# The begin of the last expert FFN: two token tiles scattered earlier, without the wait for the second norm, and fewer matmuls of ones

## The edit

On GpSimd the scatters of tiles 0 and 1 of the first step are issued ahead of the third unit's product (where before only the wait for `index` stood), those of tiles 2 and 3 right behind the fourth unit's product, and thus ahead of the second step's `inverse_std`. Before, tiles 0 and 1 followed the fourth unit, and tiles 2 and 3 followed `inverse_std` and the wait for `x_done` of the second step; that wait is gone for this layer. On TensorE the matmuls of ones go from 20 to 8 ahead of the second step's turn, and from 18 to 4 behind its logits. On VectorE the addition `hot`, which `ranks3` waits for, comes ahead of the fourth unit's maximum.

```diff
--- before.py
+++ after.py
@@ -794,7 +794,7 @@
 
         for l in LAYERS:
             s = sems[l]
-            if l not in (LAYERS[0], "f2", "a3"):
+            if l not in (LAYERS[0], "f2", "a3", "f3"):
                 pool.wait_ge(common["x_done"], s["steps before"] * TPI)
             if l == "a0":
                 pool.memset(ones_r[:, :].bitcast(F32), 1.0).then_inc(aug_ready, 1)
@@ -813,8 +813,6 @@
                 experts2()
                 continue
             if l == "f3":
-                for t in range(2, TPI):
-                    sort(0, t)
                 experts3()
                 break
             def add_next(b):
@@ -847,7 +845,8 @@
                         if i == STEPS - 1 and u == 1:
                             pool.wait_ge(sems["f3"]["gap"], 1)
                         if i == STEPS - 1 and u == 2:
-                            pool.wait_ge(*of("index", 1))
+                            for t in range(2):
+                                sort(0, t)
                         pool.wait_ge(*W(s, "rec", i, 4, u + 1))
                         h = OWN3 if u == 3 else 0
                         if not h:
@@ -862,7 +861,7 @@
                         for n in range(3):
                             lower_part(l, n)
                     else:
-                        for t in range(2):
+                        for t in range(2, TPI):
                             sort(0, t)
 
             if l == "a0":
@@ -2027,10 +2026,10 @@
                 ins.then_inc(s["y_full"], 1)
 
             pe.wait_ge(*of("index", 1))
-            stay_busy(20, 0)
+            stay_busy(8, 0)
             turn_x(s, 1)
             logits3(1)
-            stay_busy(18, 0)
+            stay_busy(4, 0)
             choose(0)
             for n in range(2):
                 turn_slot(n)
@@ -2572,11 +2571,12 @@
             for i in range(STEPS):
                 more = i + 1 < STEPS
                 for u in range(4):
+                    if not more and u == 2:
+                        hot(0, "f3")
                     if u < 3 and (i, u) not in ((1, 0), (0, 1)):
                         maximum(i, u + 1)
                     if not more and u == 2:
                         parts(0, "f3")
-                        hot(0, "f3")
                     if (i, u) == (0, 0):
                         second_half(between)
                     else:
```

## What the kernel has to compute

```python
def _L3_ffn_ref(x, Wgate, bgate, W1, b1, W2, b2, Wg, bg, Wl, bl, W3, b3):
    gout = x @ Wgate + bgate                        # 8 logits per token
    topv, topi = jax.lax.top_k(gout, 2)
    topw = jax.nn.softmax(topv, axis=-1)
    combine = jnp.sum(jax.nn.one_hot(topi, 8, dtype=x.dtype) * topw[..., None], axis=-2)
    z = (jnp.einsum('bsh,ehf->bsef', x, W1) + b1) * (jnp.einsum('bsh,ehf->bsef', x, W2) + b2)
    g = jnp.einsum('bsef,efg->bseg', z, Wg) + bg
    o = g * jax.nn.sigmoid(g) * (jnp.einsum('bsef,efg->bseg', z, Wl) + bl)
    y = jnp.einsum('bsef,efh->bseh', o, W3) + b3
    return jnp.einsum('bse,bseh->bsh', combine, y)

x = _layernorm(x + _L3_attn_ref(x, ...))            # 8 heads, softmax over 256 keys
x = _layernorm(x + _L3_ffn_ref(x, ...))
```

## Baseline

| what | value |
|---|---|
| time, median of 3 runs | 699.09 us (695.18 to 699.81) |
| the profiled execution's own time | 696.95 us |
| its span on the slowest core (core 1) | 695.0 us |
| spans of the 8 cores | 687.0 to 695.0 us |
| PE / DVE / ACT / POOL busy, share of the span | 83% / 53% / 49% / 33% |
| PE busy in the last 12 of 40 slices (tenths) | 8 8 9 9 9 9 9 9 9 9 6 0 |

### Profiler output for the unedited kernel

How to read it: one execution, slowest core, us unless ns; L and a number is a source line. 1 busy time by engine, 2 the same in 40 slices (tenths; PEclk the granted TensorE clock), 3 DMA queues, 4 the chain that set the end, 5 groups by cost and what they waited for, 6 DMA issues and landing times. The chain is left out here.

```text
span 695.0 us, 11918 instructions; the slowest of 8 cores (687.0 to 695.0 us)
## 1 busy us (share of the span) xinstructions
PE 579.0 (83%) x3878; PEld 436.3 (63%) x3878; DVE 370.2 (53%) x883; ACT 340.3 (49%) x708; POOL 231.6 (33%) x229
## 2 busy tenths in 40 slices
PE   4899988999979998777689988767766899999960
PEld 3566644787856654345359988554544688999850
DVE  4887754415168873225753334494899344333422
ACT  3487767536258765264216755326332044444420
POOL 4055653010010000134134042445977606324023
PEclk9899989999999997899869999879887899999985
DMA  2132150000000000900021321870000201211011
GB/s 70 47 93 49 29 127 1 1 1 0 1 2 3 2 2 2 265 11 1 5 83 54 89 55 35 241 217 1 1 5 9 79 9 43 62 47 36 23 42 38
DMA packets 45946, 32.67 MB, mean 47 GB/s; under 512 B 5889, under 2 KB 43570, under 8 KB 45890
## 3 DMA queue, kind: packets, MB, share of 16 engines
q1 hardware_dynamic: 43842, 27.73, 14.7%
q0 software_dynamic: 2048, 4.20, 2.0%
HBM read 23.26 MB, written 8.52 MB: 46 GB/s over the span
## 5 line engine op out<-in xcount | busy, mean ns | idle before, releaser
L2162 DVE TENSOR_REDUCE neg_max<-banks 128x4 f32<-128x1024 f32 x64 | 78.3, 1223 | 26.3 <-PE banks L1377 17.8
L939 ACT ACTIVATE early<-banks 128x1024 f32<-128x1024 f32 x64 | 64.9, 1013 | 5.8 <-PE banks L1401 5.3
L1365 PE MATMUL banks<-xT,aug 128*128 128x256 f32 x192 | 55.2, 416 | 2.8 <-DVE early L2139 1.5
L730 POOL DMA_INDIRECT sorted<-xres,aw x32 | 35.3, 1103 | 51.1 <-DVE aw L2429 26.2
L1886 PE MATMUL banks<-mid,ident 128*128 128x256 f32 x128 | 37.8, 461 | 7.2 <-ACT mid L1229 7.2
L692 POOL TENSOR_TENSOR rstd<-mv,epsc 128x4 f32<-128x4 f32 x12 | 2.4, 201 | 122.6 <-DVE mv L2110 122.6
L1545 PE MATMUL banks<-early_r,w_upper 128*128 128x512 f32 x128 | 41.6, 399 | 0.1
L1365 PEld LDWEIGHTS banks<-xT,aug 128*128 128x128 f32 x192 | 35.5, 204 | 9.8 <-DVE early L2139 2.2
L1377 PE MATMUL banks<-k_p,q_p 64*128 64x256 f32 (+1 forms) x256 | 34.3, 346 | 7.3 <-DVE neg_max L2162 5.1
L1401 PE MATMUL banks<-q_p,k_p 64*128 64x256 f32 (+1 forms) x256 | 31.9, 327 | 9.8 <-ACT early L939 7.2
L1886 PEld LDWEIGHTS banks<-mid,ident 128*128 128x128 f32 x128 | 29.6, 237 | 15.4 <-ACT mid L1229 9.8
(11 more groups left out here) (286 smaller groups left out, 1518.2 us busy)
## 6 DMA issues: line engine op xcount, KB each, us to landing
early<-in_L_ffn_h_wT SPq DMA_DIRECT2D x8, 256.0 KB, 3.0
early<-in_L_ffn_W SPq DMA_DIRECT2D x2, 1024.0 KB
early<-in_L_ffn_Wg SPq DMA_DIRECT2D x2, 1024.0 KB
early<-in_L_ffn_Wl SPq DMA_DIRECT2D x2, 1024.0 KB
sorted<-max SPq DMA_DIRECT2D x2, 960.0 KB, 8.7
uppers<-sorted SPq DMA_DIRECT2D x6, 320.0 KB, 4.3
result<-wl_place SPq DMA_DIRECT2D x30, 64.0 KB
aug<-sorted SPq DMA_DIRECT2D x6, 320.0 KB, 3.8
```

The source lines that it names most:

```text
L730: pool.indirect_dma_start(sorted3[i][:, :], bass.IndirectOffsetOnAxis(index[:, i, k, t:t + 1], 0), xres[:, i * TPI + t, :], None).then_inc ...
L939: act.activation(pT[g % 2][:, 4 * pair:4 * pair + 4, :], banks[:, 0:2, :].rearrange("p b (k q) -> p (b k) q", k=2), ACT.Exp, scale=float(H ...
L1365: ins = pe.matmul(bk[:, j_ * S:(j_ + 1) * S], aug[:, j_, col, :], xT[:, o:o + S], start=True, stop=True)
L2162: dve.tensor_reduce(neg_max[:, g % 2, :, 2 * pair:2 * pair + 2].rearrange("p q b -> p b q"), banks[:, 2:4, :].rearrange("p b (q n) -> p b ...
```

## Measured

The edit cost 0.57% of the run time.

The changed kernel took 701.90 us (median of 20 runs) against 699.12 us of the kernel before (20 runs); the ratio is 1.0057, 95% interval 1.0036 to 1.0078, so it is slower by about 4.0 us (0.0057 x 699.1; the interval is 2.5 to 5.5 us, and the two medians differ by 2.8). The ratios compare undisturbed runs alone; runs in which the cores of one die showed a lower granted clock (731.40 us, for one) are left out. The profiled execution took 701.93 us, with a span of 700.0 us on the slowest core, now core 6. Cores enter the stage at different times (the index of the first step is written between 510.9 and 523.4 us of the span), so stages are compared from the end of that write. All numbers of this table are in us, the median of the eight cores of one profiled execution.

The account below looks back on a forecast made before the run. Bound: a chain over GpSimd, VectorE and TensorE on the slowest core, then TensorE's expert loop, passing first-slot shifts on almost one for one. 699.1 + 1.3 (first slot) + 0.5 (clock), given as 700.8 us; range 696.2 to 704.5.

Parts of the forecast that it names:

- TensorE's clock: TensorE ahead of the experts: eight ones may not raise the initially low clock before the experts start, about +0.5 us.
- A clock that stays low over the first slots: Last FFN: clock low over three slots while engines exclude each other at every product, 707 us; slower by over 1%: 0.06.
- The sooner scatters do not carry the first slot: GpSimd: four scatters leave the place behind the second half's norm; slot data some microseconds sooner, alone bringing the first slot forward.
- The scatters push GpSimd's products into VectorE's work: Third and fourth units: 4.9 us of scatters and about 2 of VectorE's work; last product near 540, not 532.9 us.
- The prediction's other case, in which the engines barely collide: GpSimd and VectorE at the products: little collision, choice ends near 550, time 696.5 us; no chance of its own given.
- The second norm's rstd ends at 23.6 us instead of 18: Second half's norm: aggregates near 545.5, two to four scatters still ahead on GpSimd; rstd near 548 instead of 542.5 us.
- The rstd's 5.5 us become 2.6 at the routing choice: Second step, after turn and logits: routing choice ends near 555 us instead of 552.4.
- First slot later by 1.3 us: VectorE, behind the routing choice: the first slot's remainder moves from 554.0 to about 555.3 us, +1.3 us.
- The fewer ones only fill waiting: TensorE ahead of the second step's turn and behind its logits: the fewer matmuls of ones merely fill waiting time.

## Afterwards

### Why the prediction was right, and where one of its terms was not

The forecast was 700.8 us, slower by 1.7 us and within 1%; measured were 701.9 us and a ratio of 1.0057 (1.0036 to 1.0078), about 4.0 us. The direction was right, and the time lies in the range. The size came out at less than half, and below the interval of 2.5 to 5.5 us. The term that was mis-sized is TensorE's clock: it was set at 0.5 us and is about 2.5 us. Two errors offset each other in part, as the first slot was put at +1.3 us and its median moved by 0.56; so the total is nearer than its terms. A clock that stays low over the first slots was the forecast's own way to a loss of over 1%; it came, at a smaller price. (The terms as stated add up to 700.9, not 700.8.)

The main cause of the measured loss is TensorE's clock over the first slots of the last FFN: 2.45 of the 3.7 us that the median core loses from the index on. The changed kernel starts them at a granted clock of 0.50 (1.2 GHz) and holds it for about 10 us, where the kernel before has 1.00 (2.4 GHz); slots 1 to 6 take 14.87 us instead of 12.42. The cut of the matmuls of ones from 20 and 18 to 8 and 4 does this: with that cut alone on the kernel before they took 14.93 us, and the kernel was slower by a ratio of 1.0053 (1.0020 to 1.0086); with the new order and the old ones they took 12.29 us. Keeping the ones would not have saved the change, though: with the new order alone the kernel was slower by a ratio of 1.0093 (1.0060 to 1.0126), because its first slot came 4.7 us late. Each of the two, the cut and the new order, loses by itself, and together they lose less than the sum. In the kernel with the ones cut alone TensorE was busy for only 0.27 of the 4.00 us ahead of the first slot (core 3). In the changed kernel (core 1) it had stood idle for 7.35 us ahead of the second half's context; the clock rose to 0.93 in the stretch where the ones and the turn ended, and was back at 0.50 in the next, after 3.00 of 4.00 us busy. The Trainium skill, "TensorE: Matmul & The Clock Gate", section "What's actually happening", says that the clock follows how busy the engine has lately been, with the two levels of 1.2 and 2.4 GHz; these windows agree.

On the slowest core of the changed kernel the clock costs more. TensorE had been idle for 9.64 us ahead of the second half's context there, and the ones, the second step's turn and its logits ran at 0.50 too: from the turn's start to the logits' end 3.7 us, against 2.45 on core 1, where the clock had risen. Its first slot came at 31.66 us instead of 30.4, with the same rstd (23.65 us), and slots 1 to 6 took 15.48 us.

Point by point:

- *The sooner scatters do not carry the first slot.* This held. The last scatter of the step ended 20.4 us after the index instead of 23.7. But the first slot's remainder stands behind the second step's routing choice in VectorE's order, and the choice ended at 29.8 us. Before, it ended at 27.95 and the remainder followed at 29.1, held by the slot's data and the ones. So with the choice where it was 1.2 us could be had at most, and the choice moved by 1.8 the other way.
- *The scatters push GpSimd's products into VectorE's work, and the last product ends near 15.6 us after the index instead of 8.* It held on four of eight cores (14.9 to 15.1 us), where VectorE's product began ahead of GpSimd's, and was too long on the other four (11.5 us), where it began behind. The split reaches the first slot: its remainder starts at 28.9 to 29.0 us on these four and at 30.4 to 31.8 on the others. With VectorE's two remainders of 2048 elements moved away, the products ended at 12.8 and 13.0 us on the cores where VectorE's product began first. The prediction's other case, in which the engines barely collide and the choice ends near 550 (25.6 us after the index), did not come either: on the four cores where GpSimd's products were not held, the choice ended at 29.0 to 29.1 us. The Trainium skill, "SBUF — State Buffer", section "Who interferes with whom", says that a VectorE instruction with two inputs in SBUF and a GpSimd instruction that reads SBUF exclude each other; the trace agrees, as on core 1 VectorE's remainder took 4.43 us, where one takes 2.29 alone, and ended 2.1 us behind the product it met.
- *The second norm's rstd ends at 23.6 us instead of 18 on the core that was slowest before.* Measured on that core: 23.6. The reason was half right. The scatters were finished before the aggregates came, so here it is the late product that holds the norm. VectorE's remainders add to that, by the collision and by their own time: with them moved away the median rstd came at 21.1 us instead of 23.0. But a late product is not needed for the delay: with all eight scatters put behind the products, the products ended at 8.4 us and the rstd still at 23.05. With eight scatters ahead of the norm instead of four, the rstd is about 5.5 us late, in either place.
- *The rstd's 5.5 us become 2.6 at the routing choice (552.4 to about 555).* Measured on that core: 2.5 us. The prediction gave no reason for the smaller number. The runs show it: with the 20 ones kept the median choice ended at 32.15 us, with 8 at 29.78, so 2.4 us come from the cut of the ones, which the prediction calls mere filling.
- *First slot later by 1.3 us.* The median is 0.56 us, on the core that the prediction worked from 0.8 us (30.37 against 29.61), and from the slowest core before to the slowest after 2.05 us (31.66 against 29.61). The order of size was right.
- *"The fewer ones only fill waiting", plus 0.5 us for the clock.* This is the step that failed. With the new order and the old 20 and 18 ones the kernel took 1.0093 (1.0060 to 1.0126) times that of before: the 20 ones begin 4.5 to 6.7 us later and hold the second step's turn back, the 18 stand ahead of the first slot, which came 4.7 us late. So the ones were no filling but work on the path there. The cut saved 4.1 us at the first slot, and its price was 2.6 us of clock over slots 1 to 6, about five times the 0.5 us put down.
- *Not foreseen:* another 0.8 us between slots 15 and 19, where the second step's slots begin. With the ones cut alone it is there too (15.4 us for these four slots against 14.75 before), with the old ones it is not (14.75). TensorE waited there for a slot's data on four cores of the changed kernel (0.4 to 1.3 us) and on five of the kernel with the ones cut alone (0.3 to 0.8 us), and on no core of the two kernels with the old ones. Why the data lands later after a slower start was not settled.

### What to carry to other kernels

Issuing DMAs from an engine early costs that engine's time, and what stands behind them in its order pays: here a norm that had eight scatters ahead of it instead of four came 5.5 us late, in each of the two places tried. Ask first which of the waits ends last at the consumer; scatters that ended 3.3 us sooner were worth nothing, as the consumer's own order had a routing choice ahead of it, and that came later. Matmuls of ones have two prices to be weighed against each other at each place: time on the path when their wait is over before they are, and the clock of what follows when they are too few.

### What the runs showed of the hardware

The collision of GpSimd and VectorE had two outcomes in the same program. Where VectorE's product began first, by 0.9 us (core 1: 523.70 against 524.62 us) to 2.3 us, the engines took turns and the last product ended 15 us after the index. Where GpSimd's product began first, by 0.2 to 0.3 us, VectorE's had to wait until all three of GpSimd's were done; core 0 of the changed kernel, VectorE and then GpSimd:

```profile
516.29 7.54 DVE L2555 TENSOR_TENSOR mid<-mid 128x1280 f32<-128x1280 f32 x1
```

```profile
516.07 2.36 POOL L853 TENSOR_TENSOR mid<-mid 128x1024 f32<-128x1024 f32 x1
518.38 4.10 POOL L856 TENSOR_TENSOR mid<-mid 128x1024 f32<-128x1024 f32 x2
```

VectorE's instruction took 7.54 us where it takes 1.49 on core 1. The outcome went with which product began first on all eight cores, four each way, and again on all eight, four each way, with the new order and the old ones. That one engine can pass several instructions ahead of the waiting one in one case, and not in the other, was not expected and not explained. An indirect DMA's issue on GpSimd is held as well: 2.93 us in the kernel before beside VectorE's remainder against 0.96 alone, ending 0.95 us after the remainder did (535.97 against 535.02 on core 1). The Trainium skill, "SBUF — State Buffer", section "Who interferes with whom", tells of a tensor-tensor instruction that did not stall DMAs of GpSimd; these scatters, which read their indices from SBUF, show otherwise, and the measurement decides. Whether it is the reading of the index that waits is not shown.
